# Joining attention and gated products of a layer in one program, with the second norm spread over attention's last steps

### What does this kernel compute?

```python
def _layer(x, wqkv, qs, ksc, wo, lg, lb, w1, b1, w2, b2):
    ...
    o = local_attention(q, k, v)
    o = o.transpose(0, 2, 1, 3).reshape(b, n, INNER)
    x = x + o @ wo
    h = shift_token(x)                       # half of the features come from the token before
    mu = h.mean(-1, keepdims=True)
    var = h.var(-1, keepdims=True)
    h = (h - mu) / jnp.sqrt(var + 1e-05) * lg + lb
    h = h @ w1 + b1
    a, g = jnp.split(h, 2, axis=-1)
    h = a * jax.nn.gelu(g, approximate=False)
    x = x + h @ w2 + b2
    return x
...
x = x + linear_attention(layernorm(x))       # 16 sequences of 256 tokens, 128 features
x = x + ffn(layernorm(x))                    # two such layers
x = x + column_attention(layernorm(x))
x = x + ffn(layernorm(x))                    # the same two layers again
```

### What does the change do?

One function builds one program for the layer; the two former blocks give lists of instructions for each engine, and the gated ones follow attention's without a boundary. The norm's instructions are placed in attention's last iterations (i = 30 to 33) and behind them. Its centred values take the banks sc0, sc1, proj1, sc0, sc1, pt0, pt1, ss in this order, its variances proj0 for pairs 0 to 3 and ob for pairs 4 to 7. The shifted copies go out in groups of pairs (0, 1), (2, 3), (4, 5, 6), (7) instead of (0), (1), (2, 3), (4, 5), (6, 7). The first rows are cleared in two parts. The helper gate_normal is on DVE, gate_square and gate_inverse_root on ACT.

```diff
+SHIFTS = ((0, 2), (2, 4), (4, 7), (7, 8))
-SHIFTS = ((0, 1), (1, 2), (2, 4), (4, 6), (6, 8))
+gate_cent = lambda K, p: (K.sc[0], K.sc[1], K.proj[1], K.sc[0], K.sc[1], K.pt[0], K.pt[1], K.ss)[p]
+gate_var = lambda K, p: K.proj[0] if p < 4 else K.ob
+def gate_centre(pe, K, n, p):
+    ...
+    if p in (0, 4):
+        pe.wait_ge(S.g_z, 2 * n + 1 + p // 4)
+    if p == 0:
+        pe.wait_ge(S.f_ex, 2 * TILES * (n + 1) - 2)
+    elif p == 2:
+        pe.wait_ge(S.f_ex, 2 * TILES * (n + 1))
+    elif p in (3, 4):
+        pe.wait_ge(S.g_t, PAIRS * n + p - 2)
+    elif p in (5, 6):
+        pe.wait_ge((S.f_p0, S.f_p1)[p - 5], TILES * (n + 1))
+    elif p == 7:
+        pe.wait_ge(S.f_y, PAIRS * (n + 1))
+    pe.matmul(gate_cent(K, p)[:], K.cent_w[:], K.shifted[:, pair(p)], start=True, stop=True).then_inc(S.g_ct, 1)
+def gate_variance(pe, K, n, p):
+    pe.wait_ge(S.g_sq, PAIRS * n + p + 1)
+    if p == 0:
+        pe.wait_ge(S.f_ex, 2 * TILES * (n + 1))
+    elif p == 4:
+        pe.wait_ge(S.f_ot, TILES * (n + 1))
+    else:
+        pe.wait_ge(S.g_ln, PAIRS * n + p)
+    pe.matmul(gate_var(K, p)[:], K.mean_w[:], K.lnq[:, p % 2], start=True, stop=True).then_inc(S.g_var, 1)
...
     # TensorE, in attention's iterations
                 if 2 <= i:
                     project(i - 2)
+                if i == TILES - 1:
+                    gate_variance(pe, K, n, 0)
+                if i == TILES:
+                    gate_centre(pe, K, n, 3)
                 if 1 <= i <= TILES:
                     attend(i - 1)
+                if i == TILES - 2:
+                    gate_centre(pe, K, n, 0)
+                    gate_centre(pe, K, n, 1)
+                if i == TILES - 1:
+                    gate_variance(pe, K, n, 1)
+                    gate_centre(pe, K, n, 2)
+                if i == TILES:
+                    gate_variance(pe, K, n, 2)
+                    gate_centre(pe, K, n, 4)
+        # behind the loop
+        gate_variance(pe, K, n, 3)
+        gate_centre(pe, K, n, 5)
+        gate_variance(pe, K, n, 4)
+        gate_centre(pe, K, n, 6)
+        gate_variance(pe, K, n, 5)
+        # and in the gated list
+        up(0)
+        gate_variance(pe, K, n, PAIRS - 2)
+        gate_centre(pe, K, n, PAIRS - 1)
+        up(1)
+        gate_variance(pe, K, n, PAIRS - 1)
...
     # ScalarE
+            if i == TILES - 1:
+                gate_square(act, K, n, 0)
+                gate_square(act, K, n, 1)
+            if i == TILES:
+                gate_inverse_root(act, K, n, 1)
+                gate_square(act, K, n, 2)
             if LATE < i <= TILES:
                 keep_probabilities(i - 1)
+            if i == TILES - 1:
+                gate_inverse_root(act, K, n, 0)
+        gate_square(act, K, n, 3)
+        for p in range(2, PAIRS - 2):
+            gate_inverse_root(act, K, n, p)
+            gate_square(act, K, n, p + 2)
+        gate_inverse_root(act, K, n, PAIRS - 2)
+        gate_inverse_root(act, K, n, PAIRS - 1)
...
     # VectorE
+            if i == TILES - 1:
+                inverses(i)
+            if i == TILES:
+                gate_normal(dve, K, n, 0)
             if 1 <= i <= TILES:
                 keep_probabilities(i - 1)
+            if i == TILES:
+                gate_normal(dve, K, n, 1)
+                gate_split(dve, K, n, 0)
+        gate_normal(dve, K, n, 2)
+        gate_normal(dve, K, n, 3)
+        gate_split(dve, K, n, 1)
+        for p in range(4, PAIRS):
+            gate_normal(dve, K, n, p)
...
     # the gated list of GpSimd and of SyncE
+                pool.wait_ge(S.f_y, PAIRS * n + p + 1)
                 pool.tensor_tensor(K.X[:, pair(p)], K.X[:, pair(p)], K.Y[:, pair(p)], ALU.add).then_inc(S.f_xy, 1)
+            sp.wait_ge(S.f_wo, TILES * (n + 1))
             load_attention_weights(sp, K, n + 1)
...
         for l in range(DEPTH):
-            attention_block(nc, K, n + l)
-            mlp_block(nc, K, n + l)
+            layer_block(nc, K, n + l)
```

More of the change, by code:

```diff
@@ new lines, in gate_inverse_root, with gate_normal @@
+def gate_inverse_root(act, K, n, p):
+    S = K.s
+    act.wait_ge(S.g_var, PAIRS * n + p + 1)
+    act.activation(K.lnl[:, p % 2], gate_var(K, p)[:], ACT.Ln, bias=K.eps[:]).then_inc(S.g_ln, 1)
+    act.wait_ge(S.g_ln, PAIRS * n + p + 1)
+    if p >= 2:
+        act.wait_ge(S.g_t, PAIRS * n + p - 1)
+    act.activation(K.lnr[:, p % 2], K.lnl[:, p % 2], ACT.Exp, scale=-0.5).then_inc(S.g_rs, 1)
+def gate_normal(dve, K, n, p):
+    S = K.s
+    if p == 0:
+        dve.wait_ge(S.wm_in, MLP_LOADS * (n + 1))
+    dve.wait_ge(S.g_rs, PAIRS * n + p + 1)
+    dve.scalar_tensor_tensor(K.normed[:, pair(p)], gate_cent(K, p)[:], K.colp[:, 0:1], K.lnr[:, p % 2],
+                             ALU.mult, ALU.mult).then_inc(S.g_t, 1)
@@ new lines, in gate_split @@
+def gate_split(dve, K, n, p):
+    S, b = K.s, p % 2
+    dve.wait_ge(S.g_t, PAIRS * n + p + 1)
+    if p >= 2:
+        dve.wait_ge(S.up, 2 * len(HID_CHUNKS) * (PAIRS * n + p - 1))
+    dve.tensor_scalar(K.ghi[:, b], K.normed[:, pair(p)], K.colp[:, 1:2], None, ALU.add).then_inc(S.g_hi, 1)
+    dve.wait_ge(S.g_hi, PAIRS * n + p + 1)
+    dve.scalar_tensor_tensor(K.glo[:, b], K.normed[:, pair(p)], K.colp[:, 1:2], K.ghi[:, b].bitcast(F32),
+                             ALU.add, ALU.subtract).then_inc(S.g_lo, 1)
@@ new lines, in tensor, with centre, variance, values @@
+    def tensor(pe):
+        def centre(p):
+            if p >= 4:
+                pe.wait_ge(S.ln_nrm, entry + p - 3)
+            pe.matmul(cent[p % 4][:], K.cent_w[:], K.X[:, pair(p)], start=True, stop=True).then_inc(S.ln_cent, 1)
+        def variance(p):
+            pe.wait_ge(S.ln_sq, entry + p + 1)
+            if p >= 2:
+                pe.wait_ge(S.ln_log, entry + p - (p <= ahead))
+            pe.matmul(var(p)[:], K.mean_w[:], K.nq[:, p % 2], start=True, stop=True).then_inc(S.ln_var, 1)
+        def values(m, i):
+            if m == 0 and begin < 0:
+                pe.wait_ge(S.wa_lo, 3 * (n + 1))
+            if i >= 2:
+                pe.wait_ge(S.f_ot, TILES * n + i - 1)
+            elif m >= 1:
+                pe.wait_ge(S.f_ve, TILES * n + m)
+            split_product(pe, K, K.ob[:], m // 4, m % 4, 2).then_inc(S.f_v, 1)
+        def scores(i):
+            p, c = divmod(i, 4)
+            b = p % 2
+            if i == 0 and begin < 0:
+                pe.wait_ge(S.ln_nrm, entry + PAIRS)
+            if c == 0:
+                pe.wait_ge(S.f_tq, TILES * n + 4 * (p + 1))
+                pe.wait_ge(S.f_tk, TILES * n + 4 * (p + 1))
+            sc = score_banks(i)
+            for e in range(2):
+                if i == LATE:
+                    pe.wait_ge(S.f_m, 2 * TILES * (n + 1))
+                elif i >= 1:
+                    pe.wait_ge(S.f_ex, 2 * TILES * n + 2 * (i - (2 if i > LATE else 1)) + e + 1)
+                for g in range(2):
+                    r = slice(64 * e, 64 * e + 64)
+                    pe.matmul(sc[e][64 * g:64 * g + 64].rearrange("p (s k) -> p s k", s=2), K.identb[r, r],
+                              K.mask[r, g ^ e].unsqueeze(1).broadcast_to([64, 2, 2 * P]), start=True, stop=False)
+            for s in range(2):
+                for w in (1, 0, 3, 2):
+                    first = s * SEQ + max(0, w - 1) * WINDOW
+                    keys = slice(first, s * SEQ + (w + 1) * WINDOW)
+                    rows = slice(s * SEQ + w * WINDOW, s * SEQ + (w + 1) * WINDOW)
+                    at = s * SEQ + w // 2 * P
+                    for e in range(2):
+                        r = slice(e * DH, (e + 1) * DH)
+                        mm = pe.matmul(sc[e][w % 2 * 64:w % 2 * 64 + 64, at:at + keys.stop - keys.start],
+                                       K.qT[r, b, c, rows], K.kT[r, b, c, keys], start=False, stop=(s == 1 and w >= 2))
+                        if s == 1 and w == 2:
+                            mm.then_inc(S.f_sc, 1)
+        def turn_probabilities(i):
+            for e in range(2):
+                pe.wait_ge(S.f_pn, 2 * TILES * n + 2 * i + e + 1)
+                pe.wait_ge((S.f_tq, S.f_tk)[e], TILES * n + min(i + LEAD, TILES))
+                for k in range(4):
+                    mm = pe.transpose(pt[e][:, tokens(k)], K.prob[:, i % 2, e, k], K.ident[:])
+                mm.then_inc(S.f_pt, 1)
+        def attend(i):
+            p, c = divmod(i, 4)
+            b, r = p % 2, i % 2
+            if c == 0:
+                pe.wait_ge((S.f_vm0, S.f_vm1)[b], 32 * PAIRS * n + 64 * (p // 2 + 1))
+            pe.wait_ge(S.f_p0, TILES * n + i + 1)
+            pe.wait_ge(S.f_p1, TILES * n + i + 1)
+            pe.wait_ge(S.f_ve, TILES * n + min(i + 5, TILES))
+            if i + 5 > TILES:
+                pe.wait_ge(S.f_ot, TILES * n + i)
+            for s in range(2):
+                for k, (q0, q1) in enumerate(((0, P), (P, P + 64), (P + 64, SEQ))):
+                    for e in range(2):
+                        hc = slice((2 * c + e) * DH, (2 * c + e + 1) * DH)
```

(305 more changed lines are left out.)

626 lines of the change are left out of this document (169 added, 457 removed).

### What did one profiled run look like?

One profiled execution on the slowest core, in us unless ns is written; L12 is line 12 of the kernel. 1 busy time (PEld: TensorE's weight loads), 2 busy tenths in 40 slices (PEclk: granted clock), 3 DMA queues, 4 the chain that ended last, 5 costly groups with the idle time before them and its releaser, 6 DMA issues. The chain is left out here.

```text
span 1865.8 us, 43572 instructions
## 1 busy us (share of the span) xinstructions
PE 1701.5 (91%) x15560; PEld 1101.6 (59%) x15560; DVE 1376.7 (74%) x2369; ACT 1315.6 (71%) x4484; POOL 1117.5 (60%) x1002
## 2 busy tenths in 40 slices
PE   7998899998989999898599999799998899999989
PEld 4664677774657777454244444467776456777645
DVE  4554999983789999355488887699995488999645
ACT  4444788887358888644499998588887537888753
POOL 3554899982479999401222220699996178999620
PEclk7999999999999999999799999999999999999999
DMA  2002111103011110200765652211101202110201
GB/s 63 2 2 60 24 30 25 24 19 82 12 35 31 29 24 19 52 1 16 113 104 92 108 93 30 65 30 34 26 19 47 54 1 53 24 30 19 53 12 45
DMA packets 73214, 74.81 MB, mean 40 GB/s; under 512 B 18772, under 2 KB 56872, under 8 KB 70952
## 3 DMA queue, kind: packets, MB, share of 16 engines
q1 hardware_dynamic: 73000, 72.03, 18.8%
HBM read 27.99 MB, written 10.49 MB: 21 GB/s over the span
## 5 line engine op out<-in xcount | busy, mean ns | idle before, releaser
L498 POOL TENSOR_TENSOR rsum<-pa,pb 128x512 f32<-128x512 f32 x256 | 325.3, 1292 | 54.2 <-DVE pa L416 41.3
L768 ACT ACTIVATE ffn_prob<-sc,ffn_nmax 128x128 f32<-128x128 f32 x928 | 326.7, 387 | 5.3 <-DVE ffn_nmax L700 5.3
L842 POOL TENSOR_TENSOR ffn_prob<-ffn_prob,ffn_rden 128x512 f32<-128x512 f32 x256 | 265.2, 1057 | 75.2 <-DVE ffn_rden L710 75.0
L507 POOL TENSOR_TENSOR rsum<-rsum,ffn_rnt 128x512 f32<-128x512 f32 x256 | 261.4, 1042 | 10.9 <-ACT ffn_rnt L790 8.6
L768 ACT ACTIVATION_READ_ACCUMULATOR ffn_prob<-sc,ffn_nmax 128x1 f32 x928 | 210.5, 227 | 0.0
L426 DVE TENSOR_TENSOR pb<-proj,ffn_tab 128x512 f32<-128x512 f32 x236 | 161.1, 683 | 59.0 <-ACT rn L468 58.2
L406 PE MATMUL pt<-ident,rsum 128*128 128x128 f32 x960 | 154.6, 284 | 15.2 <-POOL rsum L507 12.5
L700 DVE TENSOR_REDUCE ffn_nmax<-sc 128x4 f32<-128x512 f32 x232 | 148.4, 680 | 13.6 <-PE sc L611 10.4
L406 PEld LDWEIGHTS pt<-ident,rsum 128*128 128x128 f32 x960 | 101.0, 141 | 96.7 <-ACT ffn_ptb L776 70.5
L621 PE MATMUL pt<-ident,ffn_prob 128*128 128x128 f32 x1024 | 144.5, 278 | 14.4 <-POOL ffn_prob L842 14.1
L1718 ACT ACTIVATE column_E<-proj,column_nm 128x256 f32<-128x256 f32 x256 | 123.4, 510 | 44.1 <-DVE column_nm L1642 43.7
(11 more groups left out here) (272 smaller groups left out, 4368.2 us busy)
## 6 DMA issues: line engine op xcount, KB each, us to landing
ffn_v<-ffn_v SPq DMA_DIRECT2D x128, 128.0 KB, 2.3
column_ks<-qk_parts SPq DMA_DIRECT2D x64, 128.0 KB
rn<-Y SPq DMA_DIRECT2D x32, 128.0 KB, 2.3
qk_parts<-column_hi SPq DMA_DIRECT2D x64, 64.0 KB, 2.0
qk_parts<-column_lo SPq DMA_DIRECT2D x64, 64.0 KB, 2.0
column_qs<-qk_parts SPq DMA_DIRECT2D x32, 128.0 KB
column_qs<-qk_parts SPq DMA_DIRECT2D x64, 64.0 KB
rn<-Y SPq DMA_DIRECT2D x32, 127.5 KB, 2.4
```

The costliest lines, as they stand in the source:

```text
L498: pool.tensor_tensor(K.sm[:, r, w], K.m1[:, r, w], K.m2[:, r, w], ALU.add).then_inc(S.f_sum, 1)
L507: pool.tensor_tensor(heads(K.sm[:, r, w]), heads(K.sm[:, r, w]), K.rnt[:, r, w * HEADS:(w + 1) * HEADS].unsqueeze(2).broadcast_to([P, HEAD ...
L768: ins = act.activation(K.prob[:, r, e, k], score_banks(i)[e][:, tokens(k)], ACT.Exp, bias=K.nmax[:, r, e, k:k + 1], accum_out=K.den[:, r, ...
L842: pool.tensor_tensor(K.prob[:, r, e], K.prob[:, r, e], K.rden[:, r, e].unsqueeze(2).broadcast_to([P, 4, P]), ALU.mult).then_inc(S.f_pn, 1)
```

### How fast was the old version?

| | before |
|---|---|
| median of 3 runs, us | 1874.98 (1874.9 to 1876.33) |
| profiled execution, us | 1867.61 |
| its span, us | 1865.8 |
| mean granted TensorE clock | 0.974 |
| PE busy, us (share of the span) | 1701.5 (91%) |
| DVE busy | 1376.7 (74%) |
| ACT busy | 1315.6 (71%) |
| POOL busy | 1117.5 (60%) |

### Faster or slower?

The edit saved 1.2% of the run time.

| | before | after |
|---|---|---|
| median, us | 1874.94 (1867.35 to 1876.33, 4 runs) | 1851.43 (1847.90 to 1854.14, 4 runs) |
| profiled execution, us | 1867.61 | 1854.08 |
| its span, us | 1865.8 | 1852.3 |
| mean granted TensorE clock | 0.974 | 0.971 |
| PE busy, us (share of the span) | 1701.5 (91%) | 1699.6 (92%) |

The ratio of after to before is 0.9882, 95% interval 0.9864 to 0.9900, that is 18.7 to 25.5 us less. No engine does less work but ScalarE, which runs one table load fewer in each layer and is 4.1 us less busy. What went is waiting.

A forecast was written before the change was run, and what follows sets the result against it. ScalarE was taken to set the pace between attention and the first gelu. Gains of 2 x 5.4 + 2 x 4.5 = 19.8 us over four layers gave 1855 us, between 1846 and 1865 in 8 cases of 10.

The forecast's parts named there:

- the overlap: Attention's end: the norm starts while attention's last three steps wait for GpSimd's 2.0 us products; no separate size given.
- the chain: Norm between attention and first gelu: ScalarE's square, logarithm and exponential, about 2.15 us a pair through TensorE, eight times.
- The gated stage behind keeps its pace: Behind the first gelu: the gated stage neither gains nor loses, so the earlier start is kept whole.
- The last projection: Attention's end, first layer: three centrings and three variances in front move it to near 449 us from 443.6.
- The first gelu: Gated stage's start, first layer: near 462.5 us instead of 467.90, 5.4 us earlier; 4.5 taken in odd layers.
- GpSimd's additions: Odd layers: 10.0 us for eight, now beside VectorE's splits, so the gain is taken as 4.5 us instead of 5.4.
- The stall of about 2 us: Norm's end: pair 7's centring waits behind the first product and variance 6, as variances 4 to 7 share one bank.
- The strongest way to the other side: Norm before attention's own instructions on TensorE and ScalarE: attention ends some 11 us later, about 1879 us; slower given 0.05.

The follow-up runs named there:

- the repeat: The changed kernel timed once more with no edit, beside the kernel before: 1850.15 us beside 1872.51, ratio 0.9888 (0.9871 to 0.9905).

### Why was the prediction right, and where its reasons were not?

The forecast was 1855 us, 19.8 less than before, and 1851.4 was measured; the number and its range held. Its account of the time did not: the first gelus gained 26.1 us in sum, 6.3 more than forecast, and 10.0 us that the forecast put at nothing were lost behind them. The two errors pull opposite ways, so that the number came out so near is in part luck.

**The main cause is the boundary between the two programs of a layer.** With the two programs joined and the norm left wholly behind attention, the stretches from attention's last score maximum to the last down product (the seams) take 371.0 us in sum over the four layers, with 388.3 before and 372.3 and 370.8 in two traces of the whole change; timed, that kernel has a ratio of 0.9908 (0.9890 to 0.9925), the whole change 0.9888 (0.9871 to 0.9905) on the same chip. With the norm drawn in but the boundary kept the stretches take 386.3 us, ratio 0.9984. Before, TensorE ended attention's last projection at 443.6 us and then idled 2.84 us, because all engines had to meet, and VectorE still had a 0.7 us sum and SyncE 1.1 us of copy issues in front of the meeting. Only the centrings of the last two of eight pairs need these. Moving just this sum and this copy into the second program, with both programs kept, gave 12.1 of the joined kernel's 17.3 us in the seams, and 7.1 to 14.2 us timed (ratio 0.9943). TensorE's idle time at the boundary fell from 2.84 to 0.56 us with it, 9.1 us over four layers, and the clock no longer fell behind it.

**The forecast put the gain down to the overlap.** It said that the chain starts while attention's last steps wait for GpSimd, and listed the boundary beside it without a price of its own. The overlap does bring the first gelu forward, by another 2.0 to 2.3 us a layer over the joined kernel (27.8 to 28.2 us behind the last score maximum instead of 30.1 to 30.4). All of this, 8.7 us in the first trace, is lost again in the next step. With that loss taken away the overlap is worth 8.4 us: 362.5 us in the seams against the joined kernel's 371.0.

**"The gated stage behind keeps its pace" is the step that failed.** From the first gelu to the fourth it took 5.7 us before and, in two traces, 7.2 to 8.7 after, which lost 10.0 and 8.5 us over the four layers. With the first two up products done early, TensorE has nothing left between the norm's last variance and the first down product: it idles 4.3 us, through ScalarE's last root, its 1.28 us table load, the first gelu and VectorE's product. Its granted clock is 0.51 from 464.8 to 471.7 us, the first products behind that idle time: the 1.2 GHz level. Four matmuls without use in the idle time, 3.6 us together, kept it at 1.00, brought the 5.7 us back in all four layers and made the kernel 5.7 us faster than the change alone (1844.4 and 1850.2 us; 8.3 to 9.7 us in the seams). That the clock is set by how busy the engine has been recently is also what the Trainium skill says, in "TensorE: Matmul & The Clock Gate", Part 1, under "What's actually happening"; this pair of traces agrees, with 0.51 against 1.00 over the same instructions.

**Sizes.** The last projection was forecast 5.4 us later, for the norm's matmuls in front of it; it came 4.7 to 4.9 us later in the first trace of the change. The first gelu was forecast 5.4 us earlier in layers 1 and 3 and 4.5 in layers 2 and 4; it came 6.6 earlier in the first three and 6.2 in the fourth. A part of the miss is that the boundary's idle time let the clock fall as well: in the six seams (two traces) of the kernel before where it fell right behind the boundary the first gelu comes 34.75 us behind the last score maximum, in the two where it did not after 34.11. GpSimd's additions, for which the forecast took off 0.9 us in layers 2 and 4, cost nothing that shows: the first gelu comes after 28.13 and 27.93 us there, after 28.12 in the other two. The stall of about 2 us that was forecast at pair 7 is in the trace, as 1.74 and 0.62 us of ScalarE's idle time before the last square and the last logarithm. In sum: 26.1 us at the first gelus, 10.0 lost to the clock, 16.0 left, with 19.8 forecast.

**The strongest way to the other side** was that attention would end 11 us later, because the norm's instructions stand in front of its own. It ended 4.7 to 4.9 us later, a little less than the 5.4 us that the forecast had for the matmuls put in front of it.

**What stays open.** The timed gain has an interval of 18.7 to 25.5 us, and 17.8 to 24.2 in the repeat, and the traces' seams give 16.0 and 17.5. For all four variants the seams' gain lies inside the timed interval; for the whole change it falls short by 2.7 and 0.3 us. A second trace of the kernel before has a span of 1870.5 us and of the change 1847.4, which would make the difference 23.1 us; the first two made it 13.5. The stretches between the seams vary by 5.5 us from trace to trace in code that is the same, and which of the two kernels draws more of that in its timed executions wasn't settled. Nor do the runs take apart the 5.2 us that joining gave over moving the tail.

### What carries over to other kernels?

Before pricing a boundary between programs, list what each engine still has to do in front of it: the idle time of the busiest engine is set by the longest of these tails, and a tail whose result is wanted late (here a sum and a copy for the last two of eight pairs) can move over the boundary, which gave 12.1 of the 17.3 us that joining the programs gave, for a few lines. Work that is drawn forward leaves a hole where it was: ask which engine idles there and whether TensorE's clock falls behind it, and count the next products at the lower level. An overlap that only brings forward a start can be worth nothing until that hole is filled: here nothing as the change stood, and 8.4 us with four useless matmuls in the hole.

### What did the runs show of the hardware that was not expected?

- Behind 2.84 us without a matmul, after attention's end had kept TensorE only partly busy, the granted clock fell in six of eight seams (two traces of the kernel before), to 0.57 from 446.9 to 450.4 us in the first, and did not fall in the other two. With 0.56 us of idle time at the same place it stayed full in all four seams.
- Behind 4.3 us of idle time the clock fell in all eight seams of two traces of the change. This cost 1.4 to 2.9 us a layer, and 3.6 us of useless matmuls in that idle time cost nothing that can be seen.
- The table load took 1.28 us, and the gelu began 0.01 us behind it, at 464.25. The Trainium skill gives, in "ScalarE: Activation LUTs", What ACT_TABLE_LOAD costs, the same 1.28 us and a drain of about 1.4 us on top; this trace shows no such time between the exponential's end at 462.94, the load at 462.96 and the gelu, and the measurement decides.
- The meeting of the engines itself is short: when SyncE's last copy issue was done at 445.55 us, the next program's first instructions began at 446.20.
